# A graph network on one core: where the last normalisation's roots and coefficients are made, and in what type edge types are spread

**Trace summary.** One profiled execution on the slowest core, in us unless ns is written; L12 is line 12 of the kernel. 1 busy time (PEld: TensorE's weight loads), 2 busy tenths in 40 slices (PEclk: granted clock), 3 DMA queues, 4 the chain that ended last, 5 costly groups with the idle time before them and its releaser, 6 DMA issues. The chain is left out here.

```text
span 3681.5 us, 98704 instructions
## 1 busy us (share of the span) xinstructions
PE 3010.4 (82%) x23260; PEld 2486.5 (68%) x23261; DVE 2636.5 (72%) x9263; ACT 1485.0 (40%) x5473; POOL 2580.5 (70%) x2666
## 2 busy tenths in 40 slices
PE   7999999999999678788887887468888877777775
PEld 5988888888888566666666666346666655555554
DVE  7666666666665566667676666878888878778776
ACT  3655665665556444444444444621111111111114
POOL 2777777777777777777777777257777777777750
PEclk9999999999999999999999999789999999999998
DMA  5333333333322444444444444355656656556542
GB/s 143 109 104 104 105 106 105 106 106 105 105 103 98 130 142 143 142 141 143 142 142 143 142 143 142 109 158 173 180 172 181 176 174 181 172 175 183 173 134 70
DMA packets 375749, 506.45 MB, mean 138 GB/s; under 512 B 186608, under 2 KB 234296, under 8 KB 375596
## 3 DMA queue, kind: packets, MB, share of 16 engines
q0 software_dynamic: 98736, 234.36, 22.9%
q1 hardware_dynamic: 207465, 178.27, 16.5%
q10 hardware_dynamic: 69520, 93.50, 7.2%
HBM read 345.52 MB, written 160.33 MB: 137 GB/s over the span
## 5 line engine op out<-in xcount | busy, mean ns | idle before, releaser
L624 POOL DMA_INDIRECT ring<-scaled_nodes,gather_idx x880 | 860.0, 977 | 371.4 <-issue 284.6
L590 POOL DMA_INDIRECT rows_by_source<-ring,scatter_idx x880 | 867.2, 985 | 296.3 <-issue 219.3
L1584 PE MATMUL bank<-rel_parts,acc 125*128 125x258 bf16 x7920 | 961.9, 274 | 103.5 <-DVE acc L1154 103.5
L605 POOL DMA_INDIRECT ring<-in_x_dram,gather_idx x880 | 840.5, 955 | 285.6 <-issue 285.6
L1584 PEld LDWEIGHTS bank<-rel_parts,acc 125*128 125x128 bf16 x7920 | 756.5, 98 | 249.8 <-DVE acc L1154 144.9
L1759 PE MATMUL bank<-product,onehot_w 128*128 128x257 f32 x1760 | 499.7, 406 | 181.8 <-DVE product L1388 177.4
L1759 PEld LDWEIGHTS bank<-product,onehot_w 128*128 128x128 f32 x1760 | 290.8, 193 | 298.1 <-issue 199.0
L885 ACT CAST gather_idx<-records 128x4 int32 (+1 forms) x220 | 43.3, 197 | 970.7 <-DMA ring<-scaled_nodes,gather_idx 970.7
L1238 DVE TENSOR_TENSOR acc<-acc,bank 128x129 f32 x880 | 255.0, 290 | 246.2 <-PE bank L1647 159.1
L1726 PE MATMUL bank<-rel_parts,ring 125*128 125x257 bf16 x2640 | 376.7, 278 | 54.8 <-DVE ring L1376 54.7
L1402 DVE TENSOR_TENSOR acc<-acc,bank 128x257 f32 x880 | 368.1, 418 | 70.6 <-PE bank L1759 13.3
(11 more groups left out here) (220 smaller groups left out, 4208.0 us busy)
## 6 DMA issues: line engine op xcount, KB each, us to landing
ring<-early_relation_rows SPq DMA_DIRECT2D x220, 387.0 KB
ring<-rows_by_source SPq DMA_DIRECT2D x220, 325.0 KB
early_relation_rows<-product ACTq DMA_DIRECT2D x220, 258.0 KB
early_relation_rows<-product ACTq DMA_DIRECT2D x220, 129.0 KB
records<-edge_records SPq DMA_DIRECT2D x880, 2.0 KB
rows_by_source<-ring,scatter_idx POOLq DMA_INDIRECT x880
ring<-in_x_dram,gather_idx POOLq DMA_INDIRECT x880
ring<-scaled_nodes,gather_idx POOLq DMA_INDIRECT x880
```

What stands on the lines that cost most here:

```text
L590: pool.indirect_dma_start(row_dram, bass.IndirectOffsetOnAxis(ap=scatter_idx[m][:, s:s + 1], axis=0), out_rows[m][:, s * W0:(s + 1) * W0], ...
L605: pool.indirect_dma_start(xg[q][:, s * H:(s + 1) * H], None, x_halves, bass.IndirectOffsetOnAxis(ap=gather_idx[q][:, s:s + 1], axis=0)).th ...
L624: pool.indirect_dma_start(hg[q][:, s * W1:(s + 1) * W1], None, h_dram, bass.IndirectOffsetOnAxis(ap=gather_idx[q][:, s:s + 1], axis=0)).th ...
L1584: mm = pe.matmul(banks[t][:, 0:W1], early_onehot[q][:, c0:c0 + P], rel_part[part][:, k * W1:(k + 1) * W1], start=(part == 0 and k == 0), s ...
```

**Timings so far.**

- time, median of 3: 3684.73 us
- profiled execution: time / span: 3683.32 / 3681.5 us
- TensorE matmul busy: 3010.4 us (82%)
- VectorE busy: 2636.5 us (72%)
- GpSimd busy: 2580.5 us (70%)
- ScalarE busy: 1485.0 us (40%)
- mean granted TensorE clock: 0.975 of full speed
- 3560 to 3600 us of the span: PE, DVE, ACT busy, granted clock: 27.98, 29.04, 13.43 us, 0.84
- 3600 to 3640 us: the same: 27.98, 28.57, 21.48 us, 0.86
- 3640 to 3682 us: the same: 17.25, 23.42, 18.61 us, 0.76

**Computes.**

```python
def layernorm(x): return (x - mean(x)) / sqrt(var(x) + 1e-5)

# layer 0: weighted means over the edges, in both directions
x_fwd = segment_sum(w * x[dst, :128], src) / clip(deg_src, 1)
x_bwd = segment_sum(w * x[src, 128:], dst) / clip(deg_dst, 1)
x = layernorm(x + concat([x_fwd, x_bwd]))

# layer 1: messages by edge type
m = clifford_linear(x[src] * relation_emb[edge_type], msg_w, msg_b)
m = m * sigmoid(relation_emb[edge_type] @ gate_w.T + gate_b)
m = m * max(deg_src[src] * deg_dst[dst], 1) ** -0.5
agg = segment_sum(m, dst)
x = layernorm(x + clifford_linear(x + agg, upd_w, upd_b))
```

**Modification.** The square roots of a batch are taken inside the next batch's tiles (after tile 2) in place of after them, and its coefficients are made inside the next batch's residual sums (after tile 4) in place of behind the next batch's statistics. The column of edge types is centred (minus R // 2) when it is copied out of the records, to bf16, the spreading product uses the bf16 identity, and the copy from PSUM is a plain one.

```diff
+    ROOT_AT, COEFFICIENTS_AT = 2, 4
-        assert R <= 512
+        assert R - R // 2 <= 256 and R // 2 <= 256
-        type_col = [sb(f"type_col{q}", [P, UNROLL], F32) for q in range(2)]
+        type_col = [sb(f"type_col{q}", [P, UNROLL], BF16) for q in range(2)]
             def type_column(i, q, e, first, num):
                 act.wait_ge(early_spread, e)
-                act.copy(type_col[q][:, 0:num], rec_col(i, q, 3)[:, first:first + num]).then_inc(early_col_ready, 1)
+                act.activation(type_col[q][:, 0:num], rec_col(i, q, 3)[:, first:first + num], ACT.Copy, scale=1.0,
+                               bias=-float(R // 2)).then_inc(early_col_ready, 1)
             def copy_early_types(spread, e, num):
...
-                act.activation(types_early[:, 0:num * P], spread[:, 0:num * P], ACT.Copy, scale=1.0, bias=-float(R // 2)
-                               ).then_inc(early_copied, 1)
+                act.copy(types_early[:, 0:num * P], spread[:, 0:num * P]).then_inc(early_copied, 1)
...
(type_columns and copy_types of the third pass: the same)
...
             for g in range(BATCHES):
                 for j in range(BN):
...
                     if g >= 2:
                         normalise1(g - 2, j)
-                if g:
-                    root(g - 1)
+                    if g and j == ROOT_AT:
+                        root(g - 1)
...
             def residual1(g):
...
+                    if g and j == COEFFICIENTS_AT:
+                        coefficients1(g - 1)
                 y.then_inc(y1_ready, 1)
...
-            residual1(0)
-            for g in range(1, BATCHES):
+            for g in range(BATCHES):
                 residual1(g)
-                coefficients1(g - 1)
...
                 for t in range(num):
-                    mm = pe.matmul(spread[:, t * P:(t + 1) * P], type_col[q][:, t:t + 1].broadcast_to([P, P]), ident[:, :],
+                    mm = pe.matmul(spread[:, t * P:(t + 1) * P], type_col[q][:, t:t + 1].broadcast_to([P, P]), ident_bf[:, :],
                                    start=True, stop=True)
...
(spread_types of the third pass: the same)
```

More of the change, by code:

```diff
@@ L872, in type_columns @@
                     act.wait_ge(types_spread, i * 2 + (q - 1))
-                act.copy(type_col[q][:, 0:BY_PE[q]], rec_col(i, q, 3)[:, EARLY[q]:UNROLL]).then_inc(type_col_ready, 1)
+                act.activation(type_col[q][:, 0:BY_PE[q]], rec_col(i, q, 3)[:, EARLY[q]:UNROLL], ACT.Copy, scale=1.0,
+                               bias=-float(R // 2)).then_inc(type_col_ready, 1)
             def copy_types(q, n, peel):
@@ L878, in copy_types @@
                     act.wait_ge(type_onehot_ready, n - 1)
-                act.activation(types_bf[:, 0:BY_PE[q] * P], type_bank[:, 0:BY_PE[q] * P], ACT.Copy, scale=1.0, bias=-float(R // 2)
-                               ).then_inc(types_copied, 1)
+                act.copy(types_bf[:, 0:BY_PE[q] * P], type_bank[:, 0:BY_PE[q] * P]).then_inc(types_copied, 1)
             def indices1(i, q, peel):
@@ L1438, in _, with coefficients1 @@
             edges1(PAIRS - 1, last=True)
+            def coefficients1(g):
+                q = g % 2
+                dve.wait_ge(std_ready, g + 1)
+                dve.reciprocal(rroots[q][:, 0:BN], roots[q][:, 0:BN]).then_inc(rstd_ready, 1)
+                dve.wait_ge(rstd_ready, g + 1)
+                dve.scalar_tensor_tensor(out=shift[q][:, :], in0=pairs_of(mean_var[q], 0), scalar=-1.0,
+                                         in1=rroots[q][:, 0:BN], op0=ALU.mult, op1=ALU.mult).then_inc(coef_ready, 1)
             def residual1(g):
@@ L1458, in residual1 @@
                 mean_and_var(y1[g % 3], g % 2, g + 1, under_root[g % 2][:, 0:BN], stats1_ready, var1_ready, eps1_added)
[L1460 to L1466, removed]
             dve.wait_ge(rel_rows_ready, PAIRS * sum(BY_PE))
@@ L1716, in spread_types @@
                     mm = pe.matmul(type_bank[:, t * P:(t + 1) * P], type_col[q][:, t:t + 1].broadcast_to([P, P]),
-                                   ident[:, :], start=True, stop=True)
+                                   ident_bf[:, :], start=True, stop=True)
                 mm.then_inc(types_spread, 1)
```

**Forecast.** The prediction took GpSimd's DMA issues to bound the three streaming stages and ScalarE's wait for VectorE's coefficients to hold the end stage: 3684.7 - 18.5 - 3 - 2 = 3661.2 us, forecast as 3661 us, between 3653 and 3669.

**Effect.** Change in run time: -0.76%.

The changed kernel takes 3657.41 us (3655.08 to 3659.48, four runs) against 3684.7 us, a ratio of 0.9924 with a 95% interval of 0.9907 to 0.9942. It is 27 us faster.

The account below looks back on a forecast made before the run.

Parts of the forecast that it names:

- GpSimd paces the three passes: Three streaming stages: GpSimd's indirect DMA issues leave almost no gap, so bf16 spreading products give only 2 us.
- Five batches at 10.5 us: End stage, second to seventh batch: coefficients inside the sums let VectorE set the pace, 14.21 to 10.5 us each, 18.5 us.
- the 0.4 us a batch for TensorE restarting at a low clock: End stage: allowance of 0.4 us added to some 10.1 us a batch, giving 10.5.
- The end, 3 us: End of the end stage: ScalarE normalises the last batch but one under the last statistics; VectorE's 3.71 us wait nearly goes.
- The rival: End stage: ScalarE's root wait starves TensorE, batches keep 14.2 us, time 3683 us; chances 0.06 within 0.2%, 0.01 slower.

**Why the prediction was right.**

The main cause of the gain is the place of the coefficients (reciprocal roots and shifts) in the end stage. There ScalarE could not write the first normalised rows of a batch before VectorE had made the previous coefficients, which stood behind the current batch's statistics; the copies that feed TensorE stood behind that, so ScalarE, TensorE and VectorE took turns. A batch took 14.21 us on the mean; with roots and coefficients inside the sums it takes 10.04 or 10.05 us in four of six intervals (10.19 and 11.13 us in the others). With the end stage changed alone the kernel took 3656.8 us beside 3682.5 us, a ratio of 0.9941 (0.9927 to 0.9954); the whole change gave 0.9924 (0.9907 to 0.9942).

- **GpSimd paces the three passes, so the bf16 products give 2 us at most.** Right in kind. With the edge types alone the kernel took 3684.2 us beside 3682.5 us (ratio 1.0001 to 1.0019), though the products' busy time in the first two passes fell from 250.9 to 109.8 us. The 2 us that were put into the sum for it weren't there. The prediction also called those 250.9 us all the fp32 products and let 150 of them go; the third pass had another line of them, 87.0 us, which went to 48.6 us, so 179.5 us went in all. TensorE's total fell by 130 us only, since other products of the same count showed longer: one group went from 282.9 to 300.7 us, another from 233.6 to 252.0. No run made GpSimd's own issues cheaper; that they are the limit is read from the even gaps before them and from what TensorE's work did not change. The Trainium skill, "Perfetto Trace Analysis", section "What 'DMA-bound' means", names as one of the limits the sequencer that issues DMAs, its track solid with their slices. This trace fits the limit but not the solid track: an issue takes 0.95 to 0.99 us and 0.3 us stand before the next, four times a group, 5.1 us, so that the issues fill 74 to 76% of a pass.
- **A harder test of the same.** With 8 of every 12 products for the first two passes' rows of edge types left out of the new kernel, TensorE was busy for 307 us less and the kernel was not faster than the new one: 3670.9 us. It shows that TensorE's amount of work there is not the limit. It doesn't show that taking it away is free: the granted clock of a stretch fell to 0.84, GpSimd's issues of the first pass took 11.9 us longer in all, and the time rose by 13 us.
- **Five batches at 10.5 us in place of 14.21, worth 18.5 us.** Right; measured 19.6. The pace without the wait, 9.73 us, plus two small operations gave 10.1, and the kernel took 10.05. The term that missed a little is the 0.4 us a batch for TensorE restarting at a low clock: TensorE still pauses for about 2.3 us a batch, but the granted clock stayed at 1.00 in four of the five batches. In the last one it fell to 0.85, and that batch took 1.1 us more. The edge types don't bring it about by themselves: with the end stage changed alone the last batch kept its clock and took 10.05 us, and so it did (10.04 us) in the kernel that had the new edge types but 8 of 12 products left out.
- **The end, 3 us.** Measured 3.9: the last reciprocal comes 3.7 us sooner after the last statistics begin (3.59 us in place of 7.33), since the seven normalisations that ScalarE writes ahead of the last root no longer wait for coefficients behind the last statistics; they began 1.8 us ahead of them, in place of 3.7 us behind their start.
- **The rival, that ScalarE's new wait starves TensorE and nothing is gained.** The wait is there, 2.4 us a batch, but ScalarE has copied the first three tiles of VectorE's next batch by then, and VectorE waited for TensorE 0.9 us in the whole stage, against 21.5 us before. Where the coefficients were put after tile 6 and the roots after tile 4, the rival came partly true: TensorE paused for up to 3.45 us, had 0.71 or 0.84 of its clock in every second batch, and the five batches took 53.1 us where the change took 51.5. The time, 3660.0 us (3656.3 to 3664.3), can't be told from the change's.
- **What the prediction left in one piece:** it took the whole 4 us a batch as ScalarE's wait for the coefficients. With TensorE kept at work in its old pause by products that nobody reads, and all else as before, most batches took 12.42 us and the kernel 3675.9 us beside 3682.3 (ratio 0.9972 to 0.9993). So of the 19.6 us, by the profiled executions, about 9.0 (71.05 - 62.07) were slow tiles behind the pause and 10.6 the pause itself. The Trainium skill, "TensorE: Matmul & The Clock Gate", section "What's actually happening", says that the array's clock is gated to half, 1.2 of 2.4 GHz, unless recent activity releases it. The trace agrees: in the old kernel, behind a pause of 4.64 us, transposes stood up to 2.13 us apart in a batch with a granted clock of 0.88, and 1.08 us apart at full clock.
- **Range and sum.** 3661 us was forecast, 3657.4 measured. Between the profiled executions the gain was 26.3 us, 2.8 more than the 23.5 forecast: 1.1 us more in the batches, 0.9 us at the end and a start of the end stage 3.1 us earlier, less the 2 us that were booked for the passes and 0.3 us that the first interval lost and the sum left out. The medians lie another 1 us apart. That the sum comes so near owes something to chance, as the 3.1 us were in no term of it. That earlier start isn't the edge types' doing as far as can be seen: in the kernels that share all code ahead of the end stage with the new one the first statistics began at 3581.0, 3582.6, 3586.4 and 3588.0 us, and with the old edge types at 3581.9, 3584.1 and 3590.0 us. It is within what one execution differs from the next. The end stage's own terms, 18.5 and 3 us, are the part of the sum that the runs bear out (19.6 and 3.9).

What held the old end stage wasn't the roots: with the roots moved and the coefficients left behind the statistics the kernel took 3686.7 us beside 3682.5 us, and the five batches 70.6 us. Whether the coefficients could have moved without the roots wasn't tried.

**What to carry to other kernels.**

Where three engines work through batches, look at which engine stands still at the batch's edge, and for which small result; a result that is needed two batches later belongs inside the next batch's loop, ahead of that batch's long serial piece, and far enough ahead of its user. An engine that is 90% busy may still be off the path: here TensorE was busy for 95% of a stretch of the first pass (89% after the change), the engine with even gaps of 0.3 us before every issue was the limit as far as the runs show, and taking 130 us of work from TensorE gave nothing. And when a pause of TensorE goes away, most of its slow tiles behind the pause go too; a filler in the pause tells how much each was worth. A later place isn't free either: with the coefficients two tiles later the wait was back.

**What the runs showed of the hardware.**

In the changed kernel TensorE kept its full clock behind pauses of 2.26 to 2.42 us in four batches and lost it in the fifth, behind a pause of 2.26 us (granted clock 0.85). With the end stage changed alone, and with products left out of the passes, it kept the clock behind pauses of 2.25 to 2.42 us in all ten such batches. With roots and coefficients placed two tiles later it lost it behind 2.03, 2.15 and 3.45 us and kept it behind 1.30 us. So a pause's length alone doesn't tell. Behind the old kernel's pauses of 4.64 us it lost it each time (0.88 over a batch), and ten products in that pause, 4.48 us together, kept it at 1.00. Nor does the clock need a long stop to fall: with products left out of the passes TensorE was busy for 68% of a stretch in place of 89%, and the clock granted over it was 0.84. In that kernel the issues of GpSimd's scatters averaged 998 ns, 985 with all products (981 to 990 in the six other kernels of this case), which isn't explained. Runs of the kernel before lay between 3672.2 and 3688.9 us (21 runs) and, in another set, between 3677.7 and 3690.5 us (18 runs), so a difference of 3 us between single executions says nothing.
